# Transposed probabilities: 32x32 blocks on VectorE and a DRAM scratch in place of TensorE transposes

## The chip, the cores and the metric

The kernel runs on all 8 cores of one Trainium2 chip. Each core computes two of the 16 sequences of the batch, and no core talks to another. The metric is the device time of the slowest core in microseconds (us). PE is TensorE (PEld its weight loads), DVE is VectorE, ACT is ScalarE, POOL is GpSimd, and SP is SyncE, which here only issues DMAs. A small q behind an engine's name (SPq) is its instruction queue.

## The reference, cut to what matters

Everything is fp32. L is 256 positions, D 128, with 16 heads of 8 values each, 8 experts and F = 512.

```python
q, k, v = heads(w @ Wq.T), heads(w @ Wk.T), heads(w @ Wv.T)
rp = heads(r @ Wr.T)                                    # r: sinusoids of 2L-1 distances
AC = einsum('bhid,bhjd->bhij', q + u_bias, k)
BD = rel_shift(einsum('bhid,hjd->bhij', q + v_bias, rp))
attn = softmax((AC + BD) / sqrt(8), axis=-1)
x = layernorm(w + einsum('bhij,bhjd->bhid', attn, v))
scores = softmax(x @ Wg + bg); top 2 of 8 experts
h = relu(x @ W1[e] + b1[e]); eo = h @ W2[e] + b2[e]     # all 8 experts, all tokens
out = layernorm(x + sum over the top 2 of score * eo)
```

## The kernel before

The program is written by hand: each engine has one queue of instructions in the order of the code, and semaphores join the queues. Nothing reorders them, so an instruction that waits holds up all that stands behind it on its engine.

**Attention, 16 steps.** A step `s` computes one tile of scores for 64 queries, 4 heads and both sequences: four slices `t` of 128 rows by 256 keys in PSUM. The rows of a slice are 16 queries times 8 units (head, sequence). In a step PE does `content(s)` (8 products with the keys), then `relative(s)` (32 short products that add the position term). DVE takes the row maxima (`row_maxima`), ACT the exponentials into `probs` (`take_exps`, 4 instructions), and the scores live in two PSUM slots used in turn. Every second step, DVE prepares `rel_rows` (`spread_relative`) and POOL `key_rows` (`spread_keys`) for the next two.

**Transposes before.** The product with the values needs the keys on the partitions. Two steps behind the scores (`LAG_T`), PE transposes the 8 blocks of 128x128 of a step (`turn_probs`) into two PSUM banks, and DVE and ACT copy one bank each to `probsT` (`copy_turned`).

**Parts.** Four steps make a part (128 queries, 8 heads, both sequences), and there are 4 parts. `value_products(part)` is 32 PE products. It is followed by `copy_heads` on ACT (PSUM to `o_sb`), `turn_heads` on PE (4 transposes) and `norm_heads` on DVE, which divides by the row sums. Two parts make a half of the tokens, after which come the residual, the layernorm, a transpose and the gate logits of that half.

**Experts, 64 chunks.** The loop over `n` runs `hidden(n)` (3 PE products; both operands are split in a high and a low part), and 6 chunks behind it `expert_out(m)` (3 products). Chunks 0 to 31 are the first half of the tokens, 32 to 63 the second. Per chunk ACT makes `h_full`, DVE its high part, POOL (or DVE, each fourth) its low part. The last part of the attention and the tokens of the second half are worked in between at hand-written places: `AT_TURN`, `AT_VALUES`, `AT_HEADS`, `AT_NORMALISE`, `AT_XT` (transpose of the tokens), `AT_LOGITS` and others are values of `n`.

**Expert weights.** SP loads 16 weight blocks of 256 KB into 8 slots of `raw`. ACT rounds one in each step (`round_weights`) and POOL makes its low part. Blocks 8 to 15 wait for a slot.

## Time and profile before

| | us |
|---|---|
| median of 2 runs (152.34 and 153.82) | 153.08 |
| the profiled execution's own time | 153.71 |
| its span, first to last instruction, slowest core | 151.9 |
| spans of the 8 cores | 149.5 to 151.9 |

| stage of the span | from, to | length |
|---|---|---|
| loads, projections, steps 0 and 1 | 0 to 21.47 | 21.5 |
| scores of steps 2 to 15 | 21.47 to 86.59 | 65.1 |
| experts, first half of the tokens (chunks 0 to 31) | 86.59 to 115.8 | 29.2 |
| experts, second half, and the end | 115.8 to 151.9 | 36.1 |

The profile is that of one execution on the slowest core. It lies 0.6 us above the median of the runs, and its time is 1.8 us more than its span.

### The profile page before, as it was taken

The numbers are of one execution on the slowest core, as the hardware profiler recorded it, in microseconds if no ns is written. First come the engines' busy times: TensorE is split into PE (matmuls) and PEld (weight loads), VectorE is DVE, ScalarE is ACT, GpSimd is POOL, SyncE is SP. The second block draws the span as 40 slices with busy tenths as digits, with TensorE's granted clock in tenths as the row PEclk, the third lists the DMA queues.
The fourth block names the chain that finished last, engine by engine and source line by source line (L and its number), as shares of the span: only waits on it lengthen the run. The fifth ranks groups of instructions, "written<-read, shape, count | busy, mean of one in ns | idle before, by whom it ended". The sixth has DMA issues, their size and how long they took to land.

```text
span 151.9 us, 5069 instructions; the slowest of 8 cores (149.5 to 151.9 us)
## 1 busy us (share of the span) xinstructions
PE 139.5 (92%) x2088; PEld 121.7 (80%) x2088; DVE 111.4 (73%) x252; ACT 99.1 (65%) x229; POOL 75.0 (49%) x79
## 2 busy tenths in 40 slices
PE   7699969999999999999999968999999998999950
PEld 7356737679968988989789867999989988999930
DVE  0068597869427584477946799998997999999952
ACT  3049979985556656368973858469759765687610
POOL 8000271946372373833533425656676755766730
PEclk9999999999999999999999999999999999999996
DMA  4987002222211220000000000000000000000001
GB/s 73 242 265 266 19 4 71 73 73 69 69 32 46 73 69 4 6 0 4 0 4 4 0 0 4 4 4 0 0 2 4 0 0 0 4 0 28 11 0 35
DMA packets 7335, 5.95 MB, mean 39 GB/s; under 512 B 656, under 2 KB 6032, under 8 KB 7312
## 3 DMA queue, kind: packets, MB, share of 16 engines
q1 hardware_dynamic: 7024, 5.24, 12.1%
q10 hardware_dynamic: 288, 0.39, 1.0%
q8 instruction: 16, 0.26, 0.7%
q14 instruction: 7, 0.06, 0.1%
HBM read 5.37 MB, written 0.26 MB: 37 GB/s over the span
## 4 chain that ended last, share of the span: by engine, by line
PE 59%; DVE 20%; issue 8%; ACT 6%; DMA 3%; POOL 0%; DVEq 0%; ACTq 0%
PE ps L416 17%; PE ps L399 10%; PE ps L431 9%; DVE h_high L844 6%; PE ps L447 5%; DVE x_sb L856 4%; DMA wT_sb<-wT_dram 3%; ACT table L917 3%; PE ps L355 3%; PE ps L595 2%; PE ps L592 2%; PE ps L580 2%; PE ps L593 2%; PE ps L579 2%; PE ps L578 2%
## 5 line engine op out<-in xcount | busy, mean ns | idle before, releaser
L294 POOL TENSOR_TENSOR h_low<-h_full,h_high 128x256 fp32r<-128x256 f32 x48 | 35.8, 764 | 21.6 <-DVE h_high L844 21.6
L962 ACT ACTIVATE probs<-ps,neg_max 128x256 f32<-128x256 f32 x64 | 25.1, 478 | 19.8 <-DVE neg_max L792 18.2
L1032 ACT ACTIVATE h_full<-ps,small 128x256 f32<-128x256 f32 x64 | 29.1, 478 | 12.6 <-PE ps L580 8.6
L416 PE MATMUL ps<-table,rel_rows 128*32 128x198 f32 (+59 forms) x1024 | 32.0, 275 | 0.0
L416 PEld LDWEIGHTS ps<-table,rel_rows 128*32 128x32 f32 x1024 | 24.7, 110 | 6.3 <-issue 2.3
L792 DVE TENSOR_REDUCE neg_max<-ps 128x4 f32<-128x1024 f32 x15 | 18.3, 1223 | 11.3 <-PE ps L416 11.3
L844 DVE CAST h_high<-h_full 128x256 fp32r<-128x256 f32 x64 | 21.3, 357 | 2.0 <-ACT h_full L1032 1.7
L273 POOL TENSOR_TENSOR key_rows<-q_key,first_in 128x1024 fp32r<-128x1024 f32 x7 | 15.2, 2171 | 14.1 <-DVE q_key L650 14.1
L399 PE MATMUL ps<-keys,key_rows 128*128 128x256 f32 x128 | 19.4, 294 | 0.5 <-issue 0.4
L399 PEld LDWEIGHTS ps<-keys,key_rows 128*128 128x128 f32 x128 | 16.3, 189 | 3.9 <-issue 3.5
L578 PE MATMUL ps<-xh,w1h 128*128 128x256 f32 x64 | 19.2, 301 | 0.0
L339 POOL TENSOR_TENSOR w2l<-raw,w2h 128x512 fp32r<-128x512 f32 x8 | 10.2, 1282 | 18.2 <-ACT w2h L950 18.2
L339 POOL TENSOR_TENSOR w1l<-raw,w1h 128x512 fp32r<-128x512 f32 x8 | 10.5, 1315 | 16.2 <-ACT w1h L950 16.2
L431 PE MATMUL ps<-later,probs 128*128 128x128 f32 x128 | 16.8, 274 | 1.8 <-DVE probsT L695 1.7
L592 PE MATMUL ps<-h_high,w2h 128*128 128x256 f32 x64 | 18.5, 289 | 0.0
L595 PE MATMUL ps<-h_low,w2h 128*128 128x256 f32 x64 | 18.2, 284 | 0.3 <-POOL h_low L294 0.3
L580 PE MATMUL ps<-xh,w1l 128*128 128x256 f32 x64 | 18.0, 282 | 0.0
L579 PE MATMUL ps<-xl,w1h 128*128 128x256 f32 x64 | 18.0, 281 | 0.0
L593 PE MATMUL ps<-h_high,w2l 128*128 128x256 f32 x64 | 17.9, 280 | 0.0
L695 DVE COPY probsT<-ps 128x512 f32<-128x512 f32 x17 | 11.5, 682 | 7.0 <-PE ps L431 7.0
L431 PEld LDWEIGHTS ps<-later,probs 128*128 128x128 f32 x128 | 14.2, 141 | 2.8 <-ACT probs L962 2.3
L667 DVE TENSOR_TENSOR rel_rows<-q_rel,first_in 128x1024 f32<-128x1024 f32 (+3 forms) x9 | 13.6, 1512 | 0.0
(91 smaller groups left out, 239.7 us busy)
## 6 DMA issues: line engine op xcount, KB each, us to landing
raw<-W_dram SPq DMA_DIRECT2D x16, 256.0 KB, 6.6
table_sb<-table_in_dram SPq DMA_DIRECT2D x1, 320.5 KB, 6.3
wT_sb<-wT_dram ACTq DMA_DIRECT2D x1, 256.0 KB, 5.1
wtok_sb<-w_tok_dram SPq DMA_DIRECT2D x1, 256.0 KB, 9.4
out_dram<-out_sb SPq DMA_DIRECT2D x2, 128.0 KB, 2.0
first_in<-queries_in_dram SPq DMA_DIRECT2D x1, 152.0 KB, 4.7
later<-later_in_dram ACTq DMA_DIRECT2D x1, 128.0 KB, 6.5
small<-small_in_dram SPq DMA_DIRECT2D x1, 28.0 KB, 6.0
```

The lines of the kernel that those rows point to most:

```text
L294: return engine.tensor_tensor(h_low[:, n % HBUF, :], h_full[:, n % FBUF, :], h_high[:, n % HBUF, :].bitcast(F32), ALU.subtract)
L399: nc.tensor.matmul(ps[:, bank, cols], rows.rearrange("p i h b -> p (i h b)"), keys[:, sg, k, :], start=k == 0 and t % 2 == 0, stop=False)
L416: last = nc.tensor.matmul(ps[g * STRIP:g * STRIP + n * SR, bank, cols.start + j0:cols.start + j1], lhs, table[:, sg, window:window + j1 - ...
L431: last = nc.tensor.transpose(ps[:, T_BANK + jh, t * P:(t + 1) * P], probs[:, e % 2, t, jh * P:(jh + 1) * P], ident)
L578: nc.tensor.matmul(o, w1h[:, e, part], xh[:, half, :], start=True, stop=False)
L579: nc.tensor.matmul(o, w1h[:, e, part], xl[:, half, :], start=False, stop=False)
L580: nc.tensor.matmul(o, w1l[:, e, part], xh[:, half, :], start=False, stop=True).then_inc(h_done, 1)
L592: nc.tensor.matmul(o, high, h_high[:, m % HBUF, :], start=c == 0, stop=False)
L595: nc.tensor.matmul(o, high, h_low[:, m % HBUF, :], start=False, stop=c == FC - 1).then_inc(h_used, 1)
L844: nc.vector.tensor_copy(h_high[:, n % HBUF, :], h_full[:, n % FBUF, :]).then_inc(h_high_done, 1)
L962: last = nc.scalar.activation(probs[:, s % 2, t, :], ps[:, bank, cols], ACT.Exp, bias=neg_max[:, s % 2, t:t + 1], scale=1.0)
L1032: nc.scalar.activation(h_full[:, n % FBUF, :], ps[:, h_bank(n), 0:PTOK], ACT.Relu, bias=b1_sb[:, n % CHUNKS:n % CHUNKS + 1], scale=1.0).th ...
```

## The change

PE no longer transposes the probabilities. DVE transposes them within 32x32 blocks (one instruction per step, 128x1024 elements) into `turned_sb`. This leaves each block in the partitions it came from, and the blocks have to change quadrants. For that each pair of steps goes through a scratch in DRAM: SP stores the pair with four DMAs of 256 KB, one for each strip of 32 partitions, in runs of 1 KB; when all four have landed it loads 1 MB back into `probsT`, in runs of 4 KB. So 8 pairs make 8 MB out and 8 MB in per core. The order of the tokens in a tile is changed on the host to fit.

The two PSUM banks that this frees make a third slot for scores. The products with the values of parts 0, 1, 2 and 3 now stand at step 7, step 11, chunk 3 and chunk 16 (before: steps 6, 10, 14 and chunk 8). The heads' transposes follow one step or three chunks later, stages 1 and 2 of the first half's gates move from the last step of scores into chunks 7 and 8, and the tokens of the second half follow at later chunks. The expert chunks rotate over three PSUM banks until chunk 20 instead of 12.

```diff
-LAG_T = 2
+PAIRS = STEPS // 2
+BLOCKS = L // STRIP
+VALUES_AT = {7: 0, 11: 1}
...
-        S_BANK, T_BANK, O_BANK, OT_BANK = 0, 4, 6, 7
+        S_BANK, S_SLOTS, O_BANK, OT_BANK = 0, 3, 6, 7
...
-        AT_TURN, AT_VALUES, AT_HEADS, AT_RESIDUAL, AT_ROOT, AT_NORMALISE = 4, 8, 10, 11, 14, 17
-        AT_XT, AT_SPLIT, AT_LOGITS, AT_EXP = 22, 24, 27, 28
+        AT_EXPS, AT_TURN = 1, 5
+        AT_VALUES, AT_COPY, AT_HEADS, AT_NORM = {3: 2, 16: 3}, {4: 2, 17: 3}, {6: 2, 19: 3}, {7: 2, 20: 3}
+        AT_RESIDUAL, AT_ROOT, AT_NORMALISE = 20, 22, 25
+        AT_XT, AT_SPLIT, AT_LOGITS, AT_EXP = 28, 29, 31, 33
...
+                def store_turned(pair):
+
+                    sp.wait_ge(turned, 2 * pair + 2)
+                    for g in range(STRIPS):
+                        src = turned_sb[g * STRIP:(g + 1) * STRIP, pair % 2].rearrange("p c u s k -> p c (u s k)")
+                        sp.dma_start(turned_dram[pair, :, :, g].rearrange("c j k -> j c k"), src).then_inc(
+                            stored[pair % 2], 16)
+
+                def spread_turned(pair):
+
+                    sp.wait_ge(stored[pair % 2], 16 * STRIPS * (pair // 2 + 1))
+                    if pair >= 2:
+
+                        sp.wait_ge(pv_done, pair // 2)
+                    sp.dma_start(probsT[:, pair % 2].rearrange("p h g u s k -> p h (g u s k)"),
+                                 turned_dram[pair].rearrange("(h c) j g k -> (c j) h (g k)", h=2)).then_inc(
+                                     spread[pair % 2], 16)
...
-                def turn_probs(e):
-                    pe.wait_ge(exp_done, e + 1)
...
-                            last = nc.tensor.transpose(ps[:, T_BANK + jh, t * P:(t + 1) * P],
-                                                       probs[:, e % 2, t, jh * P:(jh + 1) * P], ident)
...
+                    if s >= S_SLOTS:
+
+                        pe.wait_ge(exp_done, s - S_SLOTS + 1)
...
+                def turn_probs(e):
+
+                    dve.wait_ge(exp_done, e + 1)
+                    if e >= 4:
+
+                        dve.wait_ge(stored[e // 2 % 2], 16 * STRIPS * (e // 4))
+                    dst = turned_sb[:, e // 2 % 2, :, :, e % 2].rearrange("p c u k -> p c k u")
+                    src = probs[:, e % 2].rearrange("p t (c j) -> p c t j", j=STRIP)
+                    nc.vector.transpose(dst, src).then_inc(turned, 1)
...
                     row_maxima(s)
+                    if s >= 1:
+                        turn_probs(s - 1)
...
-                def copy_turned(e):
...
-                    nc.scalar.copy(probs_view(e, 0), turned_view(0)).then_inc(copied[0], 1)
```

On DVE, around steps 6 to 8, there stood a copy of the transposed probabilities in each step, before the maxima (`neg_max`):

```order
34 L695 COPY probsT<-ps 128x8x64 [waits turned]
35 L792 TENSOR_REDUCE neg_max<-ps 128x4 [waits exp_done,scores_done]
36 L701 RECIPROCAL recip<-ps 128x16 [waits o_turned]
37 L706 TENSOR_TENSOR attn<-ps,recip 128x2x64 [waits chain]
38 L695 COPY probsT<-ps 128x8x64 [waits turned]
39 L792 TENSOR_REDUCE neg_max<-ps 128x4 [waits exp_done,scores_done]
40 L667 TENSOR_TENSOR rel_rows<-q_rel,first_in 128x1024 [waits q_rel_made]
```

Now the block transpose of the step before stands behind the maxima of each step, and the maxima of step 8 (row 39) stand behind the heads of part 0 (rows 37 and 38):

```order
35 L803 TENSOR_REDUCE neg_max<-ps 128x4 [waits exp_done,scores_done]
36 L706 STREAM_TRANSPOSE turned_sb<-probs 128x8x16x8 [waits stored_odd_pairs,exp_done]
37 L712 RECIPROCAL recip<-ps 128x16 [waits o_turned]
38 L717 TENSOR_TENSOR attn<-ps,recip 128x2x64 [waits chain]
39 L803 TENSOR_REDUCE neg_max<-ps 128x4 [waits exp_done,scores_done]
40 L706 STREAM_TRANSPOSE turned_sb<-probs 128x8x16x8 [waits stored_odd_pairs,exp_done]
41 L675 TENSOR_TENSOR rel_rows<-q_rel,first_in 128x1024 [waits q_rel_made]
```

The transpose took the copy's place as one longer instruction, and the heads moved ahead of a step's maxima.

On PE, the same place (the end of step 7 and the begin of step 8) now reads as follows; `L461` are the products with the values, `L424` is `content(8)`, `L474` the heads' transposes, `L441` the first of `relative(8)`:

```order
295 L461 MATMUL ps<-probsT,values 32x128 [waits spread_odd_pairs,spread_even_pairs,v_copied]
296 L461 MATMUL ps<-probsT,values 32x128 x31
297 L424 MATMUL ps<-keys,key_rows 128x256 [waits key_rows_made,rel_rows_made,exp_done]
298 L424 MATMUL ps<-keys,key_rows 128x256 x7
299 L474 MATMUL ps<-later,o_sb 128x128 [waits o_copied]
300 L474 MATMUL ps<-later,o_sb 128x128 x3
301 L441 MATMUL ps<-table,rel_rows 32x132
```

The products with the values now wait for two DMAs, and the heads' transposes stand between `content` and `relative` where the probabilities' transposes (`L431` before) stood.

On SP, the weight blocks 8 to 15 stood alone and in a row. Now two of them, a pair's four stores and its load back alternate (from block 8 on):

```order
7 L312 DMA raw<-W_dram 128x4x128 [waits w_low] x2
8 L319 DMA turned_dram<-turned_sb 32x8x256 [waits turned]
9 L319 DMA turned_dram<-turned_sb 32x8x256 x3
10 L328 DMA probsT<-turned_dram 128x2x1024 [waits stored_even_pairs]
11 L312 DMA raw<-W_dram 128x4x128 [waits w_low] x2
12 L319 DMA turned_dram<-turned_sb 32x8x256 [waits turned]
13 L319 DMA turned_dram<-turned_sb 32x8x256 x3
14 L328 DMA probsT<-turned_dram 128x2x1024 [waits stored_odd_pairs]
```

The load back of a pair (row 10) waits for its stores, and the next pair's weights and stores stand behind that wait.

## Rows read from the trace of the kernel before

**Rows 1.** The page: busy time, share of the span and instructions of each engine.

```profile
PE 139.5 (92%) x2088; PEld 121.7 (80%) x2088; DVE 111.4 (73%) x252; ACT 99.1 (65%) x229; POOL 75.0 (49%) x79
```

**Rows 2.** By stretch: length, busy (x) of PE, PEld, DVE, ACT, POOL; PEclk, DMA share, GB/s.

```profile
21.47:86.59 65.12, 64.91 (x1342) 55.44 (x1343) 43.65 (x60) 45.01 (x102) 31.39 (x21) 1.00 0.12 35
...
86.59:97.00 10.41, 8.40 (x126) 7.89 (x117) 10.10 (x24) 5.92 (x15) 5.35 (x7) 1.00 0.01 2
97.00:106.00 9.00, 9.00 (x80) 8.97 (x77) 8.19 (x29) 7.16 (x16) 5.29 (x8) 1.00 0.01 4
106.00:115.79 9.79, 9.55 (x81) 9.37 (x81) 9.12 (x29) 6.89 (x16) 7.39 (x11) 1.00 0.00 1
```

**Rows 3.** The chain that ended last, steps 9, 12 and 14: start, us, what.

```profile
53.51 1.15 PE ps L399 x8
54.66 0.87 PE ps L431 x8
55.53 1.95 PE ps L416 x55
...
73.02 1.06 PE ps L431 x8
...
77.41 1.89 PE ps L447 x64
```

**Rows 4.** Groups by line and form: busy us, mean ns | idle before, its releaser.

```profile
L792 DVE TENSOR_REDUCE neg_max<-ps 128x4 f32<-128x1024 f32 x15 | 18.3, 1223 | 11.3 <-PE ps L416 11.3
L695 DVE COPY probsT<-ps 128x512 f32<-128x512 f32 x17 | 11.5, 682 | 7.0 <-PE ps L431 7.0
L741 DVE COPY xfull<-ps 128x256 f32<-128x256 f32 x2 | 0.8, 418 | 2.4 <-ACT xh L975 2.4
L706 DVE TENSOR_TENSOR attn<-ps,recip 128x128 f32<-128x128 f32 x4 | 1.2, 291 | 0.1
L701 DVE RECIPROCAL recip<-ps 128x16 f32<-128x16 f32 x4 | 1.0, 247 | 0.0
```

**Rows 5.** The timeline: start, busy us, engine, line; a hand-over, and POOL beside DVE.

```profile
54.72 2.30 DVE L667 TENSOR_TENSOR rel_rows<-q_rel,first_in 128x1024 f32<-128x1024 f32 x1
...
58.82 1.57 ACT L962 ACTIVATE probs<-ps,neg_max 128x256 f32<-128x256 f32 x4 [1.41 <-DVE neg_max L792]
60.26 0.64 ACT L950 CAST w2h<-raw 128x512 fp32r<-128x512 f32 x1
...
62.06 0.59 ACT L945 COPY o_sb<-ps 128x512 f32<-128x512 f32 x1
```

**Rows 6.** DMA by stretch: the first loads, and one weight block alone.

```profile
12.00:14.00 2.00, 2.00 (x65) 1.41 (x67) 1.97 (x4) 1.93 (x8) 0.00 (x0) 1.00 1.01 326
55.00:56.50 1.50, 1.50 (x41) 1.18 (x43) 1.50 (x1) 1.50 (x5) 0.94 (x1) 1.00 0.60 175
```

**Rows 7.** Its issue; GB/s of 54 to 58 in 0.1 us; landing; GB/s of 0 to 4.

```profile
53.98 0.37 SPq L313 DMA_DIRECT2D raw<-W_dram  x1
...
GB/s 0 0 0 0 0 0 0 0 0 0 82 169 179 200 169 179 236 287 287 236 241 200 108 36 15 0 0 0 0 0 0 0 0 0 0 0 0 0 0 0
...
raw<-W_dram SPq DMA_DIRECT2D x1, 256.0 KB, 2.8
...
GB/s 0 0 0 0 0 0 0 0 0 0 0 0 0 0 0 0 0 0 0 12 0 73 109 134 122 45 131 57 134 41 106 159 192 265 232 314 348 292 355 363
```

**Rows 8.** The timeline of DVE at steps 1 and 2.

```profile
21.29 1.21 DVE L792 TENSOR_REDUCE neg_max<-ps 128x4 f32<-128x1024 f32 x1
22.53 0.76 DVE L650 SCALAR_TENSOR_TENSOR q_key<-ps,first_in,q_key 64x512 fp32r<-64x512 f32 x1
23.32 0.77 DVE L643 TENSOR_SCALAR q_rel<-ps,first_in 128x512 f32<-128x512 f32 x1
```

**Rows 9.** The timeline of DVE at the gates and in the experts.

```profile
85.35 0.16 DVE L775 TENSOR_REDUCE red<-gate 128x2 f32<-128x16 f32 x1
...
94.97 0.28 DVE L844 CAST h_high<-h_full 128x256 fp32r<-128x256 f32 x1
```

More of the change, by code:

```diff
@@ L304, in _, with load_weights @@
                 sp.dma_start(bg_sb[:], bg.partition_broadcast(P)).then_inc(more_loaded, 16)
-                for k in range(2 * E):
+                def load_weights(k):
                     slot = k % RAW
@@ L313, in _ @@
                     sp.dma_start(dst, src).then_inc(raw_loaded[slot], 16)
+                def store_turned(pair):
[11 more added lines that the diff above has]
+                                     spread[pair % 2], 16)
+                for k in range(RAW):
+                    load_weights(k)
+                for pair in range(PAIRS):
+                    for k in range(RAW + 2 * pair, min(RAW + 2 * pair + 2, 2 * E)):
+                        load_weights(k)
+                    store_turned(pair)
+                    spread_turned(pair)
                 for half in range(PASSES):
@@ L422, in relative @@
                     last.then_inc(scores_done, 1)
[L424 to L433 removed]
                 def value_products(part):
                     hg = part % HG
[L438 to L439 removed]
+                    for pair_spread in spread:
+                        pe.wait_ge(pair_spread, 16 * (part + 1))
                     if part:
@@ L1101 @@
     out = nc.dram_tensor("out_dram", (TILES, P, D), F32, kind="ExternalOutput").ap()
-    attention_moe_kernel(nc, *args, out)
+    turned = nc.dram_tensor("turned_dram", (PAIRS, BLOCKS, STRIP, STRIPS, 2 * P), F32, kind="Internal").ap()
+    attention_moe_kernel(nc, *args, out, turned)
     r = run_bass_kernel_spmd(nc, in_maps, core_ids=list(range(NCORES)))
-    results = np.stack([r.results[c]["out_dram"] for c in range(NCORES)]).reshape(NCORES, PASSES, NB, P, D)
-    return np.ascontiguousarray(results.swapaxes(1, 2)).reshape(B_ALL, L, D)
+    results = np.stack([r.results[c]["out_dram"] for c in range(NCORES)])
+    results = results.reshape(NCORES, PASSES, NB, STRIPS, P // TI, PACK, D).transpose(0, 2, 1, 4, 3, 5, 6)
+    return np.ascontiguousarray(results).reshape(B_ALL, L, D)
```

165 lines of the change are left out of this document (61 added, 104 removed).

## The prediction, made before the changed kernel was run

> **What bounds the kernel now.** I read the page first: PE is busy for 92% of the span and DVE for 73% [rows 1], which as shares of the whole say little, so I cut the span at the step of scores where the pipeline is full and at the first expert chunk. In the 65.1 us of the steps 2 to 15, PE is busy for 64.9 and DVE for 43.7 [rows 2]. PE alone bounds this stage, and the chain of waits says the same: one step reads content 1.15, transposes 0.87, relative 1.95 [rows 3], with PE's rows end to end. In the first half of the experts, 29.2 us in three stretches, PE and DVE are both near full: 8.40 + 9.00 + 9.55 = 27.0 and 10.10 + 8.19 + 9.12 = 27.4 [rows 2]. So time taken from PE counts fully in the scores, if no other list is longer, and time given to DVE in the experts counts almost fully.
>
> **The two lists in the scores.** Removed from PE: one transposing slot in each of 14 steps, 0.87 us in an ordinary step, up to 1.06 behind a wait [rows 3]; with a few of the longer ones, 14 x 0.92 = 12.9. The products of part 2 (1.89 [rows 3]) leave for the experts. PE's list becomes 64.9 - 12.9 - 1.9 = 50.1. DVE loses 14 copies of 0.68 (9.5) and 1.1 of the gates, which begin at 85.35 [rows 9] ahead of the stage's end, and gains 15 block transposes.
>
> No row shows a block transpose. It reads and writes 1024 elements per partition. The nearest row is the maximum over as many elements, 1.22 [rows 4]. From below: a copy of 256 elements takes 0.418 out of PSUM but 0.28 within SBUF [rows 4, 9], and by that ratio 1.22 x 0.67 = 0.8. From above: `rel_rows`, 1024 elements within SBUF with POOL beside it, takes 2.3 [rows 5]. I take 1.22, since both are one pass with one input. DVE's list is then 43.65 - 9.5 - 1.1 + 15 x 1.22 = 51.3: by a hair the longer one, an average of 51.3 / 14 = 3.66 per step.
>
> A rule bears on this price. The transpose writes its results 128 bytes apart, and the copies of the trace that read 32 bytes apart from PSUM cost no more than contiguous ones (0.68 for 512 elements against 1.22 for 1024 [rows 4]). The Trainium skill (SBUF — State Buffer, Door 1: The DMA port swizzle) says that accesses pay a penalty when each goes to another 16-byte line. No row of this kernel shows such writes from DVE. By it the transpose would go to the upper bound, the second rival.
>
> **The hand-overs, where DVE stands still.** The heads of part 0 now stand ahead of the maxima of step 8. Count from the end of relative(7). DVE does the maxima 1.22 and a transpose 1.22, then waits. ACT starts the exponentials at 1.25 and takes 1.57, then the weights 0.64, then the copy of the heads 0.59 [rows 5]: 4.1. PE turns the heads by 4.7, and only then does relative(8), 1.95: 6.6. DVE has 3.0 of work in these 6.6 (maxima, transpose, heads 0.25 + 0.29 [rows 4]) and idles for 3.6. The same at step 12: 7.2 in all. A third pause stays as it was, 2.4 before `xfull` [rows 4]. So 51.3 + 7.2 + 2.4 = 60.9 against 65.1: **the scores gain 4.2** if the data are always there. The third slot of scores is worth nothing alone (PE hardly ever waits now), and its work here is to let PE run ahead.
>
> **The round trip through DRAM.** This is the new chain, and SP walks it alone. When it runs late, a pair costs: two weight blocks, four stores, the landing of the last store, the issue of the load, the load. Prices: the first loads run at 326 GB/s with all engines full [rows 6]; one weight block in runs of 512 bytes reaches 175 GB/s at a DMA share of 0.60 [rows 6], so 290 at full share; its issue begins at 53.98 and its bytes flow from 55.0 to 56.5 [rows 7], so 1.0 from issue to first byte and 0.3 from last byte to landing (2.8 in all [rows 7]). The load back in 4 KB runs I take at 326: 1.05 MB in 3.2. The two blocks at 290: 1.8. The stores have no row near: 1 KB runs, out of SBUF, from 32 partitions at a time. From below 326 GB/s, 3.2 us; from above the 175 to 180 that a block alone reached, 5.8. I take 250, between the two, as the run length is between theirs: 4.2. One pair is 1.8 + 4.2 + 1.3 + 3.2 = **10.5 us per pair** (bounds 9.3, with the blocks at 326 too, and 13.2, with the blocks at 180). Two steps of DVE's list are 7.3. So the DMA chain is slower than the engines, and they feel it where they wait for it.
>
> The start: the maxima of step 1 end at 22.5 [rows 8], a transpose to 23.7, the queries of group 2 (0.76 + 0.77 [rows 8]) to 25.3, maxima and transpose of step 2 to 27.8. Pair 0 lands 1.0 + 4.2 + 0.3 later in DRAM and 1.0 + 3.2 + 0.3 later in SBUF: 37.8. Pair 3 lands at 37.8 + 3 x 10.5 = 69.3. PE wants it at the end of step 11, by DVE's pace at 21.5 + 10 x 3.66 + 3.6 = 61.7. So PE stands 7.6 us in the products of parts 0 and 1 together, and nothing else on PE's queue can pass. While it stands, DVE does the transpose queued behind the maxima, and ACT and POOL catch up; I give 2.0 back. **The round trip costs 5.6 in the scores**, which end 1.4 later than before, at 88.0. Before, this slot was hidden by nothing and cost 0.9 per step.
>
> At one place the skill would make it dearer. The first loads here, across all 128 partitions, run at 326 GB/s [rows 6]; a strip of 32 is in no row. By the Trainium skill (SBUF — State Buffer, Door 1: The DMA port swizzle) partitions 0 to 31 reach 8 of the 16 ports, some 218 GB/s at best, and 0 to 63 no more than these. By that figure the stores would take an estimated 4.8 and a pair 11.1, and the time would come out some 3 us above my sum.
>
> **The experts.** DVE: three copies go (2.0), transposes 14 and 15 come (2.4), the gates' 1.1 come: +1.5. The token chain of the second half has shorter lags: normalising to transpose 3 chunks, not 5, and split to logits 2, not 3; at 29.2 / 32 = 0.9 per chunk PE reaches these waits 2.7 earlier than the data's old distance, of which I count 1.5. Together **+3.0**. Then part 3: the last transpose stands behind chunk 5, some 8.4 after the first chunk (row at 94.97 [rows 9]), and ends at 9.6. Pair 6, turned at 2.4, fills the DMA queue until 12.1, then store 4.2 + 0.3 and load 4.5: 21.1. PE stands at chunk 16 after about 16.5, so it waits 4.6. DVE is nearly full there and uses part of it: **+3.0**.
>
> **The sum.** -4.2 + 5.6 + 3.0 + 3.0 = +7.4 on the profiled execution's own 153.7: 161.1. That execution lies 0.6 above the median of the runs, so the forecast is **160.5 us**.
>
> **The rivals.**
>
> 1. *The round trip keeps pace, and the lists decide.* Stores and blocks at 326 GB/s give 9.3 per pair. Pair 0 lands at 36.8 and pair 3 at 64.7: 3.0 late, 2.0 of it given back; at chunk 16 I count +1.0. -4.2 + 1.0 + 3.0 + 1.0 = +0.8: 154. For it: the queue is full in the windows of [rows 6] at that rate. Against it: the runs of 1 KB, and all cores storing at once.
>
> 2. *The transpose is slow.* At 2.3 DVE's list is 51.3 + 15 x 1.08 = 67.5, with the pauses 2 x 2.5 (the idle shrinks as the work in the gap grows) and 2.4 it is 74.9, +9.8. The DMA is then in time in the scores. Experts +3.0 and two slow transposes' 2.2, less the wait: +12 in all, 165.
>
> 3. *The stores are slow.* At 180 a pair takes 13.2. Pair 0 lands at 39.4, pair 3 at 79.0: 17.3 late, 15.3 after the part given back. The last pair adds 6. -4.2 + 15.3 + 3.0 + 6.0 = +20: 173. By the ports' rule above, it would be half way from my value to this.
>
> 4. *Faster.* The transpose costs 0.8, and the DMAs run at the peak of a tenth of a microsecond, 363 GB/s [rows 7], not at the 326 of a whole stretch: 2.6 MB in 7.2, so 8.5 per pair. DVE's list falls by 15 x 0.42 = 6.3, under PE's 50.1, which then leads: 50.1 + 7.2 = 57.3, -7.8. Pair 3 lands at 27.0 + 8.4 + 25.5 = 60.9 and is wanted at 58: 2.9 late, 2.0 back. Experts +2.2, chunk 16 +0.5. -7.8 + 0.9 + 2.2 + 0.5 = -4.2: 149. For it: the PE slots removed are real and on the path. Against it: both prices at their best ends at once, and no whole stretch shows that rate.
>
> That the change does not do what it says, free PE, is rival 1: PE has fewer rows but idles for DVE in their place.
>
> **How the numbers follow.** Forecast (10 to 11.7 us per pair, 157 to 165): 0.46. Rival 1 (152 to 156): 0.20, nearly all within 2%. Rival 2: 0.11. Rival 3: 0.15. Rival 4: 0.08. About 2% (3.1 us) is what a measurement of this kernel tells from no change. Slower: 0.46 + 0.11 + 0.15 + 0.02 = 0.74; same 0.18; faster 0.08. The range leaves out rival 4 and the worst of rival 3: 152 to 172.
>
> **What would show it.** In the changed kernel's profile: no PE rows for the transposes; content and relative at 1.15 and 1.95 as before. A block transpose near 1.2 us. The products with the values of parts 0, 1 and 3 ended by a DMA wait on the load back, 6 to 8 us in all in the scores and 3 to 5 at chunk 16, none for part 2. Stores landing about 5.5 after their first issue when the queue is empty, load-backs 10 to 11 apart up to pair 3. DVE busy some 51 us between step 2 and the first chunk, with two pauses of 3 or more before the heads. A first expert chunk near 88. I am wrong if the load-backs come under 9 us apart (rival 1 or 4), if the transpose is over 1.6 (rival 2), or if DVE, not DMA, ends PE's waits at the products with the values.

## The result, and the profile after

The changed kernel takes 182.95 us (median of 11 runs, 180.88 to 185.37), the kernel before 152.25 beside it: ratio 1.197, interval 1.192 to 1.203. Forecast were 160.5 and a range to 172: the sign was right, the size far off. The first profile and the last four experiments ran on chips where the kernel before takes 152 to 153; the twelve others ran on two chips that gave most cores a mean clock near 0.8 whatever the kernel (the kernel before takes 165.8 on both), so these are set beside the changed kernel as it was run again on one of the two (183.8) and, where it matters, cores are compared at like clock ("undisturbed" below: a mean clock of 0.89 or more).

I read core 5 of the changed kernel: span 178.0, clock 0.92, as five others of its cores had; cores 2 and 3 stood at 0.79, and core 3 was the slowest with 181.9. By the same stages as [rows 2], steps 2 to 15, chunks 0 to 31, and the rest (us, busy of PE, PEld, DVE, ACT, POOL, PEclk, DMA share, GB/s):

```profile
19.79:95.74 75.95, 55.37 (x1166) 46.41 (x1166) 56.29 (x52) 36.29 (x85) 32.42 (x20) 0.89 0.67 183
95.74:140.20 44.46, 31.89 (x328) 29.45 (x319) 30.58 (x86) 21.72 (x51) 18.69 (x24) 0.88 0.40 118
140.20:178.00 37.80, 29.76 (x239) 28.34 (x239) 29.67 (x98) 20.80 (x47) 18.99 (x26) 0.98 0.03 8
```

The stages were 65.1, 29.2 and 36.1. PE's 64.9 busy of 65.1 became 55.4 of 76.0: it lost its slots, and 20.6 us in which it stands were added. In the experts it stands 12.6 of 44.5, where it stood 2.2 of 29.2. No engine is full any more, so the bound is a chain. PE's rows show where it stands (the products with the values of the four parts, and the content behind the first):

```profile
51.84 3.64 PE L461 MATMUL ps<-probsT,values 128*32 128x128 f32 x64 [8.26 <-DMA probsT<-turned_dram]
55.41 1.99 PE L424 MATMUL ps<-keys,key_rows 128*128 128x256 f32 x8
59.66 1.22 PE L424 MATMUL ps<-keys,key_rows 128*128 128x256 f32 x8
...
76.09 3.64 PE L461 MATMUL ps<-probsT,values 128*32 128x128 f32 x64 [5.73 <-issue]
...
100.83 3.03 PE L461 MATMUL ps<-probsT,values 128*32 128x128 f32 x64 [2.89 <-issue]
...
121.20 3.64 PE L461 MATMUL ps<-probsT,values 128*32 128x128 f32 x64 [6.87 <-issue]
```

Two things stand here: waits of 8.3, 5.7, 2.9 and 6.9 (over the eight cores 7.4 to 11.9, 4.8 to 7.4, 1.5 to 3.9 and 5.9 to 7.1), and products that last up to 3.64 where the same 64 took 1.89 [rows 3]. The profile names the DMA only for the first wait. The three others end as the load back of pair 3, 5 or 7 lands: these are issued at 69.74, 93.92 and 115.77 and land 6.3, 6.8 and 5.3 later, within 0.2 us of the products' start. That the products are slow is the clock's doing. By stretch, first the wait for part 0, then its products and the content, then a stretch in which PE works:

```profile
43.50:51.84 8.34, 0.09 (x4) 0.03 (x1) 4.53 (x4) 2.53 (x6) 5.63 (x4) 0.71 0.66 214
51.84:57.70 5.86, 5.86 (x76) 5.37 (x76) 0.00 (x0) 0.59 (x1) 0.00 (x0) 0.55 0.75 231
...
60.00:68.00 8.00, 6.67 (x151) 5.84 (x149) 7.85 (x6) 4.15 (x10) 2.62 (x2) 1.00 0.90 248
```

The granted clock falls while PE stands and is 0.55, so nearly all at 1.2 GHz, in the first 5.9 us of work behind it; by 60 it is back at 2.4 GHz.

SP's queue shows the trip (start, time of issue):

```profile
27.26 3.13 SPq L319 DMA_DIRECT2D turned_dram<-turned_sb  x4
34.22 0.38 SPq L328 DMA_DIRECT2D probsT<-turned_dram  x1
34.64 1.69 SPq L312 DMA_DIRECT2D raw<-W_dram  x2
36.37 5.47 SPq L319 DMA_DIRECT2D turned_dram<-turned_sb  x4
46.48 0.38 SPq L328 DMA_DIRECT2D probsT<-turned_dram  x1
46.90 1.01 SPq L312 DMA_DIRECT2D raw<-W_dram  x2
47.95 3.36 SPq L319 DMA_DIRECT2D turned_dram<-turned_sb  x4
56.62 0.38 SPq L328 DMA_DIRECT2D probsT<-turned_dram  x1
57.04 1.01 SPq L312 DMA_DIRECT2D raw<-W_dram  x2
63.03 3.07 SPq L319 DMA_DIRECT2D turned_dram<-turned_sb  x4
69.74 0.38 SPq L328 DMA_DIRECT2D probsT<-turned_dram  x1
```

Pair 0 is in DRAM 34.22 - 27.26 = 7.0 after the first store's issue (6.5 to 7.0 over the cores), though no other pair is under way. Load-backs stand 12.3, 10.1 and 13.1 apart. The last distance holds something else: SP has issued its weight blocks at 58.05 and then waits 5.0 us, until 63.03, for the transposes of pair 3. Why they are late is on DVE and ACT:

```profile
55.54 0.59 ACT L940 COPY o_sb<-ps 128x512 f32<-128x512 f32 x1 [7.34 <-PE ps L461]
...
57.87 0.26 DVE L712 RECIPROCAL recip<-ps 128x16 f32<-128x16 f32 x1 [9.37 <-PE ps L474]
...
59.80 1.22 DVE L803 TENSOR_REDUCE neg_max<-ps 128x4 f32<-128x1024 f32 x1 [1.34 <-PE ps L441]
...
60.94 2.07 DVE L706 STREAM_TRANSPOSE turned_sb<-probs 128x1024 f32<-128x1024 f32 x1
```

The heads of part 0 stand ahead of the maxima of step 8 on DVE, and the transpose of step 7 behind these. So DVE stood for 9.4 us through PE's wait, and only then came the transpose that completes pair 3, which part 1 needs. The heads alone do not hold it up: the maxima wait another 1.34 for `relative(8)`, which stands behind PE's wait as well. **PE's wait for pair 1 delays the making of pair 3**, and in the same way the wait for pair 3 delays pair 5, whose stores SP issues at 87.08 after standing 6.9 for the transposes.

A second edge of the loop shows no cost here. `probsT` holds two pairs, so the load back of pairs 2, 4 and 6 also waits for the products of the part before (4.2, 6.5 and 4.2 us on this core), but each time something else, the last store of pair 2 or the transposes of the next pair, comes later still.

The groups (busy us, mean ns), for [rows 4]:

```profile
L706 DVE STREAM_TRANSPOSE turned_sb<-probs 128x1024 f32<-128x1024 f32 x16 | 32.8, 2049 | 0.5 <-DMA turned_dram<-turned_sb 0.5
L803 DVE TENSOR_REDUCE neg_max<-ps 128x4 f32<-128x1024 f32 x15 | 18.3, 1217 | 2.2 <-PE ps L441 2.1
```

The block transpose is 2.05, not 1.22.

### The profile page after: what moved, and what is told of

Its sections match the earlier page's. It is cut to its first block, busy times and chain, and to the rows that moved or that the text cites. A ratio compares the mean times of both kernels' runs of the same rounds, so it can differ in the third digit from the quotient of the medians.

```text
span 181.9 us, 4831 instructions; the slowest of 8 cores (176.3 to 181.9 us)
## 1 busy us (share of the span) xinstructions
PE 145.9 (80%) x1960; PEld 126.9 (70%) x1960; DVE 126.8 (70%) x251; ACT 93.0 (51%) x214; POOL 75.9 (42%) x79
## 4 chain that ended last, share of the span: by engine, by line
PE 48%; issue 14%; DMA 13%; DVE 11%; ACT 8%; SPq 3%; DVEq 0%; ACTq 0%
PE ps L461 8%; PE ps L441 8%; DMA turned_dram<-turned_sb 7%; PE ps L424 5%; PE ps L589 4%; DMA probsT<-turned_dram 4%; PE ps L606 4%; PE ps L609 4%; PE ps L591 3%; PE ps L590 3%; PE ps L607 3%; ACT table L919 3%; DMA wT_sb<-wT_dram 2%; SPq L319 2%; ACT h_full L1022 2%
## 5 line engine op out<-in xcount | busy, mean ns | idle before, releaser
L441 PE MATMUL ps<-table,rel_rows 128*32 128x4 f32 (+60 forms) x1024 | 37.8, 307 | 0.0
L441 PEld LDWEIGHTS ps<-table,rel_rows 128*32 128x32 f32 x1024 | 28.2, 122 | 7.7 <-issue 0.6
L461 PE MATMUL ps<-probsT,values 128*32 128x128 f32 x256 | 14.3, 416 | 23.4 <-issue 15.2
L706 DVE STREAM_TRANSPOSE turned_sb<-probs 128x1024 f32<-128x1024 f32 x16 | 32.4, 2027 | 0.0
L461 PEld LDWEIGHTS ps<-probsT,values 128*32 128x32 f32 x256 | 12.8, 172 | 24.1 <-issue 24.1
L364 POOL TENSOR_TENSOR w2l<-raw,w2h 128x512 fp32r<-128x512 f32 x8 | 11.6, 1456 | 33.6 <-ACT w2h L945 33.6
L424 PE MATMUL ps<-keys,key_rows 128*128 128x256 f32 x128 | 22.3, 325 | 2.0 <-issue 1.3
L424 PEld LDWEIGHTS ps<-keys,key_rows 128*128 128x128 f32 x128 | 19.0, 225 | 7.0 <-issue 5.7
L589 PE MATMUL ps<-xh,w1h 128*128 128x256 f32 x64 | 20.9, 327 | 0.0
L364 POOL TENSOR_TENSOR w1l<-raw,w1h 128x512 fp32r<-128x512 f32 x8 | 11.9, 1488 | 14.1 <-ACT w1h L945 14.1
L860 DVE SCALAR_TENSOR_TENSOR x_sb<-ps,gate,x_sb 128x128 f32<-128x128 f32 x32 | 9.6, 341 | 8.8 <-PE ps L616 8.8
```

What stands on the lines that cost most here:

```text
L424: nc.tensor.matmul(ps[:, bank, cols], rows.rearrange("p i h b -> p (i h b)"), keys[:, sg, k, :], start=k == 0 and t % 2 == 0, stop=False)
L441: last = nc.tensor.matmul(ps[g * STRIP:g * STRIP + n * SR, bank, cols.start + j0:cols.start + j1], lhs, table[:, sg, window:window + j1 - ...
L461: last = nc.tensor.matmul(ps[g * STRIP:(g + 1) * STRIP, O_BANK, q * P:(q + 1) * P], values[:, 2 * b + jh, hg * HH + h, :], probsT[:, hh, j ...
L589: nc.tensor.matmul(o, w1h[:, e, part], xh[:, half, :], start=True, stop=False)
L706: nc.vector.transpose(dst, src).then_inc(turned, 1)
```

## The experiments

**The changed kernel again**, as the base of the twelve.

> The changed kernel itself, without an edit, beside the three others of this call, since the chip of the first call granted TensorE less clock than the one of the result. All theories: 180 to 186 us; it is what the others are read against, core by core at like clock.

183.8, ratio 1.107 (1.101 to 1.112). Its undisturbed cores have a median span of 178.2 (12 cores), on the first chip 178.3; the kernel before has 149.7 in its profile and 150 here. The kernel before loses 13.6 us to the low clock (medians of its cores, 163.7 and 150.1) and the changed one 2.0 (180.2 and 178.2): PE's speed hardly sets its end any more.

**Without the round trip.** Stores and load-backs go; the values' products read what two loads at the start brought.

```diff
-                    store_turned(pair)
-                    spread_turned(pair)
+                    pass
...
-                        pe.wait_ge(pair_spread, 16 * (part + 1))
+                        pe.wait_ge(pair_spread, 16)
```

> The changed kernel without its 32 stores and 8 loads back: probsT is filled once, early, from the expert weights, so the products with the values read wrong numbers, and nobody waits for a DMA; the block transposes stay. Theory A (the trip through DRAM sets the time: some 7 us from the first issue of a pair's stores to the landing of the last, 5 for the load, and PE, standing in the products, holds up the next pair): most of the 30 us go, 158 to 162 us, the rest being the longer list of DVE (transposes of 2.05 us where I had taken 1.22). Theory B (DVE's list decides and the trip lies beside it): 172 or more. Theory C (PE's clock falls because of the kernel's mix of work, not because of waits): PE's granted clock stays near 0.92 and the products with the values stay at 3.6 us; under A the clock is back at 0.98 and they take 1.9.

Measured 159.94, against 183.8, as theory A said. Its four undisturbed cores have 155.7 to 159.0, median 156.5. So the trip is 22 of the 28.5 us between 149.7 and 178.2, and 7 remain without it. These four cores have a mean clock of 0.965 to 0.982, where the undisturbed ones of the changed kernel have 0.90 to 0.93: the drop in the clock comes with the waits.

**Half of each transpose, trip kept.**

```diff
+                    dst, src = dst[:, 0:BLOCKS // 2], src[:, 0:BLOCKS // 2]
```

> The changed kernel with each block transpose over half of its elements (four of eight key blocks; the rest of the buffer is zeroed once and stored and loaded as before, so the output is wrong). DVE has 16 x 0.95 = 15 us less. Theory A: nearly nothing comes of it, 2 to 3 us, 180 us, since DVE then waits longer for PE, which waits for the trip. Theory B: 12 us or more, 170 us or less.

182.06, on undisturbed cores 175.4 against 178.2, as theory A said: each transpose 0.93 us shorter (1115 ns) and 14 of them in the scores, 13 us off DVE's list, give at most 2.8. While the trip is late, DVE's list is hidden.

**The order of the strips.**

```diff
-                    for g in range(STRIPS):
+                    for g in (0, 2, 1, 3):
```

> The changed kernel, correct, with the four strips of 32 partitions stored in the order 0, 2, 1, 3. Theory A1 (the stores are slow since strips 0 and 1 share their way out of SBUF, which is half of it, and strips 2 and 3 the other half): neighbours in the queue now use different halves, the stores land 1 us or more earlier, 177 to 180 us. Theory A2 (the issue on SP, 0.8 us for each store, or the runs of 1 KB set the pace): no change, 183 us within 1%.

Measured 179.86, 3.9 less, undisturbed 173.3, 4.9 less. Pair 0, alone on the queue:

```profile
26.59 2.83 SPq L319 DMA_DIRECT2D turned_dram<-turned_sb  x4
32.38 0.38 SPq L328 DMA_DIRECT2D probsT<-turned_dram  x1
```

5.8 instead of 7.0 (5.5 to 5.8 against 6.5 to 7.0 over the cores). The bytes, runs and DMAs are the same; only which strips are neighbours in time differs, and that is what is shown. A possible reason is that the strips 0 and 1 share a way out of SBUF. It fits the Trainium skill (SBUF — State Buffer, Door 1: The DMA port swizzle), by which partitions 0 to 31 and 32 to 63 share one set of ports; no run looks at a port itself.

**One store over 128 partitions** (and, since the layout in DRAM changes for it, four load-backs of 256 KB, each into a strip, in runs of 1 KB).

```diff
-                    for g in range(STRIPS):
-                        src = turned_sb[g * STRIP:(g + 1) * STRIP, pair % 2].rearrange("p c u s k -> p c (u s k)")
...
+                    sp.dma_start(turned_dram[pair].rearrange("g j c k -> (g j) (c k)"),
+                                 turned_sb[:, pair % 2].rearrange("p c u s k -> p (c u s k)")).then_inc(
```

> The changed kernel, correct, with the scratch laid out by partition: a pair is stored by one DMA in runs of 8 KB from all 128 partitions, and loaded back by four DMAs of 32 partitions in runs of 1 KB. Theory A1 (strips of 32 partitions are slow either way) : store 4 to 5 us, load 6.5 to 7 us, sum about as before, 180 to 184 us. Theory A2 (runs of 1 KB and many issues are slow only on the way to DRAM): the store takes 4.5 us and the load 5.5 us, 2 us less per pair, of which the kernel feels three: 174 to 178 us.

188.97, slower by 5 (undisturbed 182.2 against 178.2), which neither theory had. Pair 0's store is in DRAM in 4.3:

```profile
27.40 0.34 SPq L317 DMA_DIRECT2D turned_dram<-turned_sb  x1
31.73 2.64 SPq L330 DMA_DIRECT2D probsT<-turned_dram  x4
```

So 1 MB out needs 4.3 as one DMA over 128 partitions in runs of 8 KB, and 7.0 as four DMAs strip by strip in runs of 1 KB; which of the three differences counts, this run does not tell. But now the loads go strip by strip, in short runs, and the next store flies beside them: pair 1's store, issued at 36.33 on this core, is in DRAM only at 46.21, 9.9 later. What pair 0's store saved is lost again. In both layouts one side of the permutation is strided.

**Half of the stores' bytes** (blocks 0 to 3 of 8). The load back reads these blocks twice and still brings 1 MB.

```diff
-                        src = turned_sb[g * STRIP:(g + 1) * STRIP, pair % 2].rearrange("p c u s k -> p c (u s k)")
+                        src = turned_sb[g * STRIP:(g + 1) * STRIP, pair % 2, 0:BLOCKS // 2].rearrange("p c u s k -> p c (u s k)")
```

> Leaves out half of the data of each store: the four stores write only blocks 0 to 3 of the 8 (512 KB per pair instead of 1 MB), and the load back reads those twice, so it is as long as before; the probabilities that the products with the values use are partly wrong. Everything else is the changed kernel. Theory A (the round trip sets the time, and its length is a matter of bytes from strips of 32 partitions): the stores' part of a late pair falls from about 5.9 to about 3.3, so a pair takes 2.6 less; four pairs stand ahead of the wait of part 1 and the last two in front of chunk 16, so the waits shrink by some 8 to 12 in all: 172 to 177 against 183.8 for the changed kernel on this chip. Theory L (the trip is latency and issue, not bytes): the store falls by under 1 us, 180 to 183.

172.47, 11.3 less; undisturbed 163.3, 14.9 less. Pair 0 now needs 30.66 - 26.66 = 4.0:

```profile
26.66 1.79 SPq L319 DMA_DIRECT2D turned_dram<-turned_sb  x4
30.66 0.38 SPq L328 DMA_DIRECT2D probsT<-turned_dram  x1
```

And PE's waits of 8.3, 5.7, 2.9 and 6.9 shrink to 1.4, 1.7, 0 and 3.4 (core 5, at 0.81; on the others 1.5 to 4.7, 1.3 to 3.6, 0 and 3.1 to 3.8):

```profile
45.69 2.31 PE L461 MATMUL ps<-probsT,values 128*32 128x128 f32 x64 [1.41 <-DMA probsT<-turned_dram]
65.42 2.31 PE L461 MATMUL ps<-probsT,values 128*32 128x128 f32 x64 [1.72 <-issue]
86.14 2.31 PE L461 MATMUL ps<-probsT,values 128*32 128x128 f32 x64
103.65 3.46 PE L461 MATMUL ps<-probsT,values 128*32 128x128 f32 x64 [3.42 <-issue]
```

3.0 us fewer per pair gave 11 to 15, at the upper end of the 8 to 12 expected or over it. The stores cost by bytes, not by latency: if half of them take 3.0 off 7.0, all of them are 6.0 and 1.0 is fixed (an estimate). A microsecond off a pair is worth several in the kernel. That the stores matter more than the load back is not shown, since no run shortened the load.

**Without the late weight blocks** (8 to 15).

```diff
-                    for k in range(RAW + 2 * pair, min(RAW + 2 * pair + 2, 2 * E)):
-                        load_weights(k)
```

> The changed kernel without the loads of weight blocks 8 to 15; their rounding reads blocks 0 to 7 again, so the second weights are the wrong ones. The trips of pairs 0 to 3 then have nothing else on the queue. Theory B (the forecast's term: two blocks cost 1.8 in every late pair): pairs 1 to 3 each start 1.8 earlier, the loads behind them too, and with the feedback from TensorE's wait the changed kernel gains 4 to 7: 177 to 180 against 183.8. Theory N (the blocks lie beside other gaps of the queue): under 2, 182 to 184.

181.36 (ratio 1.186, interval 1.177 to 1.196, against the changed kernel's 1.197): 1.6 less, as theory N said. The load-backs on core 1:

```profile
33.97 0.38 SPq L328 DMA_DIRECT2D probsT<-turned_dram  x1
36.37 3.69 SPq L319 DMA_DIRECT2D turned_dram<-turned_sb  x4
44.72 0.38 SPq L328 DMA_DIRECT2D probsT<-turned_dram  x1
...
56.10 0.38 SPq L328 DMA_DIRECT2D probsT<-turned_dram  x1
62.76 3.10 SPq L319 DMA_DIRECT2D turned_dram<-turned_sb  x4
69.22 0.38 SPq L328 DMA_DIRECT2D probsT<-turned_dram  x1
```

By the medians of the eight cores the load-backs of pairs 1, 2 and 3 come 1.7, 2.5 and 1.1 earlier than in the changed kernel. For pair 1 that is the forecast's term (1.8). But pair 3's stores still wait for the engines, here until 62.76. What a pair loses to the blocks, the loop gives back.

**Transposes that write contiguously.** The unit becomes the innermost dimension of `turned_sb` and `probsT`.

```diff
-        turned_sb = alloc("turned_sb", [P, 2, BLOCKS, SR, 2, TI])
+        turned_sb = alloc("turned_sb", [P, 2, BLOCKS, 2, TI, SR])
...
-                    dst = turned_sb[:, e // 2 % 2, :, :, e % 2].rearrange("p c u k -> p c k u")
+                    dst = turned_sb[:, e // 2 % 2, :, e % 2]
```

> The changed kernel, correct, with the inner order of the turned blocks swapped: the transpose writes 32 neighbouring elements where it wrote them 128 bytes apart, the DMAs move the same runs, and PE reads the probabilities 32 bytes apart in the products with the values. Theory S (the writes 128 bytes apart are what makes the transpose 2.05 us): it takes 1.2 us. Theory O (the instruction costs 2 cycles per element whatever it writes): 2.05 us again. Theory A of the first call (the trip sets the time): even at 1.2 us the kernel gains 2 to 4 us only. If PE pays for its strided reads, the products with the values grow beyond 3.6 us.

184.17: no change over all; its 8 undisturbed cores have 175.7 against 178.2, within the 2 to 4 us of theory A. The two groups behind it:

```profile
L706 DVE STREAM_TRANSPOSE turned_sb<-probs 128x1024 f32<-128x1024 f32 x16 | 19.7, 1234 | 0.2 <-DMA turned_dram<-turned_sb 0.2
L461 PE MATMUL ps<-probsT,values 128*32 128x128 f32 x256 | 15.7, 412 | 24.2 <-issue 14.1 <-DMA probsT<-turned_dram 10.1
```

The transpose falls from 2.05 to 1.23, the forecast's 1.22. So the writes 128 bytes apart cost 0.8. The products look nearly unharmed (412 ns against 406 in the changed kernel on core 5, 3.93 against 3.64 for the 64 of a part), but only because both are slow for another reason each, as the four mends below show. (The records of neighbouring products overlap, so 64 of 412 ns fit in 3.93 us.)

**The parts one step later.**

```diff
-VALUES_AT = {7: 0, 11: 1}
+VALUES_AT = {8: 0, 12: 1}
```

> The changed kernel, correct, with the products with the values of parts 0 and 1 one step later, at steps 8 and 12, and the normalising of the first half at step 13. Theory L (PE stands in the products and holds up the scores of the next step, whose maxima hold up the transpose of the pair before and with it the next trip, so that the waits feed one another): one step more of work hides 3 us of the first wait, and the next trip moves up with it, 2 to 6 us less, 177 to 181 us. Theory P (the trips follow each other without a gap and the DMA queue alone sets the pace): no change, since the second wait grows by what the first loses.

180.94, 2.9 less; undisturbed 173.8, 4.4 less. The first wait is 2.7 on core 3 (2.0 to 6.4 over the cores), the second 6.2 (2.7 to 6.2), and on all eight cores SP no longer stands ahead of pair 3:

```profile
55.17 0.38 SPq L328 DMA_DIRECT2D probsT<-turned_dram  x1
56.65 3.72 SPq L319 DMA_DIRECT2D turned_dram<-turned_sb  x4
66.19 0.38 SPq L328 DMA_DIRECT2D probsT<-turned_dram  x1
```

Its stores are issued at 56.65 instead of 63.03 on core 5 of the changed kernel, since PE's wait, the heads and the maxima behind it came a step later. Core 3 is the best case: by the medians of the eight cores the stores go out at 60.2 instead of 63.7, and the load-back comes 1.4 earlier (69.2 and 70.6).

**TensorE kept busy while it waits.** Useless products into a bank that is free, ahead of each wait. First 72, 48, 24 and 56, then 34, 22, 10 and 26.

```diff
+                    for _ in range((72, 48, 24, 56)[part]):
+                        nc.tensor.matmul(ps[:, OT_BANK, 0:P], ident, ident, start=True, stop=True)
```

> The changed kernel, correct, with PE given products without use (72, 48, 24 and 56 of 128x128, 0.11 us each at full clock) right before it waits for the loads back of parts 0 to 3. Theory C1 (PE's clock drops because PE stands idle there, and stays low behind the wait): the products with the values of parts 0 to 3 fall from 3.6 to 1.9 us and the content behind them from 1.9 to 1.2, 3 to 7 us less in all, 176 to 180 us. Theory C2 (the clock follows something else): no change, or some us more where the useless products outlast the wait.

208.55. I had reckoned each at half its time: 72 take 16.3 us, 0.227 each (two passes), and outlast the waits. The time says nothing, the rows behind do: products 1.96 instead of 3.64, content 1.22 instead of 1.99. The second run has the right size.

> The changed kernel with useless products of the identity on TensorE ahead of each part's wait, this time 34, 22, 10 and 26 of them, at the 0.227 us each that the longer version showed: 7.7, 5.0, 2.3 and 5.9 us, inside waits of 8.3, 5.7, 2.9 and 6.9. Theory C (a wait costs twice, since TensorE is at its lower clock for a while after it: products with the values 3.64 instead of 1.9, content 1.9 instead of 1.2): each of four places gives back about 2.4, of which what stands ahead of the next wait on the trip is partly eaten by it; 176 to 180 against 183.8. Theory D (the next wait eats all, since the trip's chain is fixed by the stores): 182 to 185, though the products with the values fall to about 2.0.

182.46 over all. Undisturbed cores have 172.9 (20 cores), 5.3 less than the changed kernel's 178.2; on the others, which set the slowest core, 178.9 against 180.2. So the undisturbed cores gain what theory C said (4 to 8), and the time over all is theory D's. On core 2:

```profile
43.47 7.86 PE L457 MATMUL ps<-later 128*128 128x128 f32 x68
51.74 1.96 PE L467 MATMUL ps<-probsT,values 128*32 128x128 f32 x64 [0.41 <-DMA probsT<-turned_dram]
53.62 1.22 PE L424 MATMUL ps<-keys,key_rows 128*128 128x256 f32 x8
```

So a wait of PE of 6 to 8 us costs its length and about 2.5 us more (3.64 - 1.96 and 1.99 - 1.22), and that is shown where the clock is granted.

**The traffic alone, in the kernel before.** Four stores and a load of the same sizes behind each of the weight blocks 8 to 13; nobody reads the result.

```diff
+                    for g in range(STRIPS):
+                        src = w1h[g * STRIP:(g + 1) * STRIP, 0:4].bitcast(F32).rearrange("p e (x k) -> p (e x) k", x=2)
+                        sp.dma_start(turned_dram[pair, :, :, g].rearrange("c j k -> j c k"), src).then_inc(
...
+                    sp.dma_start(landed[:], turned_dram[pair].rearrange("(h c) j g k -> (c j) h (g k)", h=2)).then_inc(
```

> The kernel before, with the changed kernel's DMA traffic for pairs 2 to 7 on SP's queue (behind each weight block of 8 to 13: four stores of 256 KB from strips of 32 partitions, a wait for them, a load of 1 MB into a buffer that nothing reads). No engine waits for it, but the weight blocks stand behind it. Output unchanged. Theory A (only the waiting costs): within 1 us of the kernel before on the same chip, with a pair's stores and load taking about the 10 to 12 of the changed kernel. Theory E (the traffic itself slows the engines' reads and writes): relative, content, copies and exponentials each some per cent longer, 2 to 6 us slower, and the same would be part of the changed kernel's loss.

187.2 against 165.8: both theories missed. ACT waits for weight blocks that stand on SP's queue behind the trips, and with it all behind it (the waits of core 3: total, times, longest):

```profile
ACT w2h L967 <- DMA raw<-W_dram: 24.3, 3, 12.7
```

Up to that, until step 12, a step reads content 1.28, transposes 1.05, relative 2.26 on this core, at a clock of 0.81, in one row after the other. That is 1.11, 1.21 and 1.16 times [rows 3], and the low clock alone makes a `relative` of the changed kernel 2.33 where it is 1.98: a slowing of PE by the traffic does not stand out, and one of a few per cent could not be seen, since no trace of the kernel before at this clock is at hand. What the run shows is how dear a queue with long waits is for what stands behind them.

**Combinations.** First four mends: the order of strips, contiguous writes, parts later, useless products (26, 16, 10, 20).

> The changed kernel with four edits at once: stores in the order of strips 0, 2, 1, 3; block transposes that write contiguously; the products with the values of parts 0 and 1 one step later (steps 8 and 12); useless products ahead of the four waits, 26, 16, 10 and 20 (0.227 us each). Output unchanged. If the round trip and its effects are the whole loss: the order gave 3.9 and the later place 2.9 alone, the transposes nothing alone, and once the trip is shorter the faster transposes (0.8 each) and the warm clock should count in part: 3.9 + 2 + 2 + 2 = 10, 172 to 176 against 183.8. If the gains are the same microseconds counted twice: 178 to 180. Either stays slower than the kernel before (165.9 on this chip), since the trip is still late for part 1.

184.18, outside both ranges; on undisturbed cores 174.2, only 4.0 less than 178.2. On core 5, at 0.99, the products with the values, at full clock, last as long as at half:

```profile
L467 PE MATMUL ps<-probsT,values 128*32 128x128 f32 x256 | 15.6, 412 | 1.8 <-issue 1.8
```

Then the same without the contiguous writes (and 22, 14, 8, 22 products), core 0 at 0.99:

> The changed kernel with three edits: stores in the order of strips 0, 2, 1, 3; the products with the values of parts 0 and 1 one step later (steps 8 and 12); useless products of the identity ahead of the four waits, 22, 14, 8 and 22 (0.12 us each at full clock, 0.23 in two passes). The transposes write as in the changed kernel, so the products with the values read contiguous runs of 16. On undisturbed cores the three gave 4.9, 4.4 and 5.3 us alone against 178.2. If they gain different microseconds: 163 to 166 there; if they share them: 168 to 171. The median over the slowest cores, at the lower clock, 6 to 8 above: 171 to 177, against 183.8 for the changed kernel, and 184.2 for the four edits that had the contiguous transposes as well. That difference of 7 or more would be the price of products with the values that read every eighth element (412 instead of 273 ns).

```profile
L467 PE MATMUL ps<-probsT,values 128*32 128x128 f32 x256 | 7.8, 274 | 2.4 <-issue 2.4
```

A product takes 412 against 274 ns and a part's 64 take 3.9 against 1.95, since the contiguous transpose makes PE read `probsT` at every eighth element. The layout moves the stride from DVE's writes to PE's reads. Three mends measured 175.3, ratio 1.146 (1.139 to 1.153): undisturbed 170.6, so 7.7 less than 178.3, where the three alone gave 4.9, 4.4 and 5.3, 14.6 in sum. About half of that is the same microseconds counted twice. Against the four mends the like-clock difference is 3.6 (174.2 and 170.6); the rest of 184.18 - 175.3 goes with the clocks of the two chips.

With the weight blocks issued behind the stores as well:

> The three edits of three_mends, and the two weight blocks of pairs 0 to 3 are issued behind the pair's four stores (ahead of the wait for them) instead of ahead of the stores. The stores of a pair then start without the blocks' 1.8 us, and the blocks fly while the stores land. If the blocks' bytes count wherever they stand: within 1 us of three_mends. If they fill the gap between the last store and the load back (1.3 in the forecast, no bytes): 1.0 less per pair, 2 to 4 us faster than three_mends, 168 to 174. Still slower than the kernel before on this chip (165.8).

175.13 (1.141, interval 1.130 to 1.153): the same as three mends within the error, as if the blocks' bytes count wherever they stand.

**The lists alone.** The kernel without the trip and with half of each transpose. (The expectation has 1.03 us for it; 1.11 was measured.)

> Leaves out the round trip (no stores, no load backs; the products with the values read weights that were loaded once at the start) and half of each block transpose (4 of 8 blocks, 1.03 us instead of 2.04). What is left are the two lists with their hand-overs, near the transpose that the prediction costed at 1.22. Theory F (the forecast's sum of the lists was right, and only the transpose's size was off): 15 transposes 1.0 shorter; the undisturbed cores, 156.5 with the full transposes, come to 149 to 152, the forecast's own -4.2 + 3.0 on the kernel before's 150; cores at the lower clock, where TensorE is slower and VectorE not, 153 to 156 instead of 157.6. Theory G (the hand-overs and the later chain of the tokens cost more than the forecast said): 153 to 156 on the undisturbed cores.

154.57, ratio 1.010 (1.005 to 1.014), the cores at a median of 150.6, as theory F said. On core 5, from step 2 to the first chunk:

```profile
19.99:79.56 59.57, 50.59 (x1166) 41.95 (x1167) 47.44 (x56) 35.96 (x85) 32.33 (x20) 1.00 0.17 49
```

PE's list is 50.6 (forecast 50.1). DVE is busy for 47.4 and stands for 12.1, where the forecast had pauses of 9.6. The stretch is 59.6 long instead of 65.1, and from the first chunk to the end it takes 69.6, where the kernel before takes 65.4 on this core. Core 5 is one of the two fastest: over the eight cores the stretch is 59.5 to 63.0, median 61.2.

## Why the prediction was wrong, by its steps

**What bounds the kernel before, and PE's list: right.** 50.1 forecast, 50.6 measured once nothing else stands in the way.

**The block transpose: mis-sized.** 2.05 measured, 1.22 taken, 2.3 the upper end. The row it was set by (the maxima) was right for contiguous writes (1.23). The rule of the Trainium skill that the prediction weighed (SBUF — State Buffer, Door 1: The DMA port swizzle: accesses pay when each goes to another 16-byte line) gives the direction of the rest, and 2.05 against 1.23 agrees with it. By the forecast's own sign (over 1.6) rival 2's condition came true, but not its time. Transposes 0.94 shorter give 156.5 - 150.6 = 5.9 in a kernel without the trip, and at most 2.8 under it.

**The hand-overs and the lists' sum (-4.2 and +3.0): right in kind.** With a transpose of 1.11 the scores took 3.9 less by the median of the cores (5.5 on core 5), and what follows 4.2 more on core 5. DVE's list was 47.4, where the forecast's 51.3 would be 49.6 with that transpose, and its pauses were 12.1 instead of 9.6.

**The round trip: here the forecast failed**, at the step that took 5.6 + 3.0 = 8.6 for it where it costs 22. On undisturbed cores the change costs 28.5 and the forecast had 7.4, so 21 were missing. 13 of them are the trip's (21.7 - 8.6); the other 8 are in the lists (6.8 measured without the trip, -4.2 + 3.0 = -1.2 forecast), and most of these 8 are the transpose's. The 21.7 rest on four cores of the run without the trip. Three errors stand in the trip, in this order.

1. *The chain was reckoned as if it ran free of the engines.* The forecast let SP walk pair after pair from 27.8 on and charged PE once, for the lateness of pair 3 (7.6 for parts 0 and 1). In truth PE waits at part 0 already, 8.3, because pair 1 lands at 51.8 (by the forecast's own numbers it comes at 48.3, and PE gets there at 43.5). During that wait DVE stands behind the heads and the maxima of step 8, so SP in turn stands 5.0 us, until 63.03, and part 1 waits another 5.7. The forecast counted the lateness of pair 3 once, against stores that are always ready; in truth each wait makes later pairs late. The same at the last two parts: part 2 waits 2.9 (forecast none), part 3 6.9 (forecast 4.6). "2.0 given back" did not come. The run with the later parts shows the link (once PE's wait no longer stands ahead of pair 3's transposes, SP does not stand there on any core, and its stores go out 3.5 earlier by the median); how many microseconds the loop is worth by itself stays open, for a kernel in which each transpose stands ahead of the heads and the maxima was not tried.
2. *The stores were mis-sized.* From issue to DRAM they take 7.0 (forecast 5.5); 1.2 of that go by the order of the strips. Without the forecast's 1.3 of latency that is 5.7, almost its upper bound of 5.8, where it took 4.2. The load took 5.2 to 6.8 for pairs 1 to 7 on core 5 (forecast 4.5). The weight blocks were 1.7 for pair 1 (forecast 1.8). The first two distances between load-backs, which no transpose holds up, are 10.1 to 13.2 over the cores, median 12.2, against 10.5. Rival 3 was this mechanism at 13.2 per pair, 173: the nearest of the rivals, and still 10 short, since it too let SP run free.
3. *A wait of PE was taken at its length.* It takes the clock down, and the next products and content run at 1.2 GHz: 1.7 + 0.8 = 2.5 more at each full wait. By the run with useless products that is 5.3 of the 28.5 us between 149.7 and 178.2. No term of the forecast had it: PE hardly stands in the stretches of [rows 2], and their clock of 1.00 was taken for granted.

That PE's rows read as before in steps not behind a wait, and that the load back ends PE's waits, came as told; "none for part 2" (2.9), "6 to 8 us in the scores" (14.0), "3 to 5 at chunk 16" (6.9), "DVE busy some 51 us" (56.3) and "a first expert chunk near 88" (95.7) did not.

## What to carry to other kernels

A trip through DRAM whose consumer stands in the same queue as the producer's work is a loop, not a list: ask what the consumer's wait holds up, and whether that makes a later pair of the trip late. Price the strided side of a permutation once, but look where it goes (DVE's writes, DMA's strips or PE's reads), for in none of the layouts tried here did it vanish. And a wait of TensorE as long as these (6 to 8 us) costs its length and the slow products behind it (2.5).

## What the runs showed of the hardware

- Stores of 1 MB from four strips of 32 partitions in runs of 1 KB need 7.0 us in the order 0, 1, 2, 3 and 5.8 in the order 0, 2, 1, 3; half the bytes by strips need 4.0. As one DMA over 128 partitions in runs of 8 KB 1 MB needs 4.3. All cores stored at once.
- A block transpose of 128x1024 fp32 takes 1.23 us with contiguous writes, 2.05 with writes 128 bytes apart.
- A TensorE product of 128 columns of fp32 takes 274 ns when it reads runs of 32 elements and 412 when it reads every eighth, at full clock, and 64 of them 1.95 and 3.9 us; behind a wait, at half clock, the 64 take 3.64 and 3.93.
- Keeping TensorE busy through its waits saved 5.3 us on cores with full clock, and 1.3 on cores whose clock was near 0.8 in both kernels.
